# Routing ranks summed on TensorE, a held weight load, later low halves and a last tile finished in halves

**Profiler page.** How to read it: one execution, slowest core, us unless ns; L and a number is a source line. 1 busy time by engine, 2 the same in 40 slices (tenths; PEclk the granted TensorE clock), 3 DMA queues, 4 the chain that set the end, 5 groups by cost and what they waited for, 6 DMA issues and landing times.

```text
span 1031.8 us, 13183 instructions
## 1 busy us (share of the span) xinstructions
PE 897.7 (87%) x4141; PEld 689.4 (67%) x4142; DVE 593.7 (58%) x589; ACT 465.7 (45%) x423; POOL 207.5 (20%) x196
## 2 busy tenths in 40 slices
PE   2687599499464698999999999999995999999997
PEld 2453355255342586888888888888884888887785
DVE  7999999999998899492000004200025445455543
ACT  6998999999995222223222222222222221211220
POOL 3000000100000243332332223432212221122200
PEclk9988889699686699999999999999997999999999
DMA  8413524123147468595222224422255344444411
GB/s 236 143 51 147 188 78 166 66 90 134 38 167 281 148 230 320 184 317 191 81 81 101 82 95 144 155 86 98 83 173 188 137 167 152 154 171 171 169 51 41
DMA packets 50506, 148.45 MB, mean 144 GB/s; under 512 B 15601, under 2 KB 15601, under 8 KB 50289
## 3 DMA queue, kind: packets, MB, share of 16 engines
q1 hardware_dynamic: 32480, 82.73, 23.0%
q0 software_dynamic: 12384, 45.98, 12.9%
q10 hardware_dynamic: 5616, 19.41, 4.7%
HBM read 106.32 MB, written 45.45 MB: 147 GB/s over the span
## 4 chain that ended last, share of the span: by engine, by line
PE 66%; DVE 6%; ACT 3%; issue 3%; DMA 1%; DVEq 0%; POOL 0%; POOLq 0%; ACTq 0%
PE main L1291 57%; PE psg L1291 3%; PE pst L1440 3%; PE pst L1502 1%; DVE qrow L965 1%; DVE wslots L1126 1%; ACT buckets L717 1%; PE psl L1291 1%; DVE buckets L943 1%; ACT buckets L722 1%; DMA tin<-q_dram,toku 1%; DMA tin<-y_dram,slotu 0%; DVEq L1121 0%; PE pst L1385 0%; DVE wslots L1091 0%
## 5 line engine op out<-in xcount | busy, mean ns | idle before, releaser
L1291 PE MATMUL main<-wslots,split 128*128 (+1 forms) x2496 | 589.6, 394 | 4.8 <-DVE wslots L1091 4.2
L1291 PEld LDWEIGHTS main<-wslots,split 128*128 128x128 f32 x2496 | 466.0, 189 | 104.6 <-issue 9.2
L793 ACT COPY yout<-main 128x1024 f32<-128x1024 f32 x36 | 36.5, 1014 | 300.3 <-PE main L1291 300.3
L1291 PE MATMUL main<-raw,stage 128*128 128x512 f32 x288 | 138.5, 638 | 12.8 <-DVE qrow L965 10.6
L1126 DVE CAST wslots<-stage 128x1024 fp32r<-128x1024 f32 x48 | 45.5, 948 | 178.2 <-PE main L1291 175.3
L579 POOL TENSOR_TENSOR split<-gring,split 128x1024 fp32r<-128x1024 f32 x34 | 83.1, 2445 | 255.0 <-ACT gring L787 255.0
L1291 PEld LDWEIGHTS main<-raw,stage 128*128 128x128 f32 x288 | 58.3, 208 | 81.5 <-issue 68.1
L965 DVE COPY_PREDICATED qrow<-mask,buckets 128x2048 f32<-128x2048 uint8 x36 | 89.1, 2475 | 0.4
L717 ACT ACTIVATE buckets<-xa,par 128x2048 int32<-128x2048 f32 x40 | 80.5, 2012 | 0.0
L722 ACT ACTIVATE buckets<-buckets,par 128x2048 f32<-128x2048 int32 x40 | 80.0, 2008 | 0.0
L1137 DVE CAST wslots<-wslots 128x1088 fp32r<-128x1088 f32 x8 | 5.8, 722 | 115.1 <-DMA wslots<-m_dram 115.1
(11 more groups left out here) (218 smaller groups left out, 942.8 us busy)
## 6 DMA issues: line engine op xcount, KB each, us to landing
stage<-in_L_ffn_expert_w SPq DMA_DIRECT2D x48, 512.0 KB, 5.4
y_dram<-yout ACTq DMA_DIRECT2D x36, 512.0 KB, 2.6
q_dram<-qrow SPq DMA_DIRECT2D x8, 1024.0 KB, 4.5
raw<-in_L_ffn_expert_w SPq DMA_DIRECT2D x16, 512.0 KB, 5.2
stage<-in_x SPq DMA_DIRECT2D x16, 512.0 KB, 6.1
out<-yout SPq DMA_DIRECT2D x16, 512.0 KB, 2.6
xa<-in_x SPq DMA_DIRECT2D x7, 1024.0 KB, 5.1
m_dram<-mev POOLq DMA_DIRECT2D x8, 544.0 KB, 3.0
```

Source lines behind the costliest of these rows:

```text
L793: nc.scalar.copy(yout[:, b, :], main[:, b, :]).then_inc(y_out, 1)
L1291: return nc.tensor.matmul(o, l, r, start=start, stop=stop)
```

**Old kernel.**

| what | value |
|---|---|
| median of 3 runs | 1036.37 us (1035.34 to 1037.38) |
| the profiled execution | 1033.76 us, span 1031.8 us |
| TensorE matmul busy | 897.7 us, 87% of the span |
| VectorE busy | 593.7 us, 58% |
| ScalarE busy | 465.7 us, 45% |
| GpSimd busy | 207.5 us, 20% |
| mean granted TensorE clock | 0.935 of full speed |

**Task.**

```python
q = dequantised(x)                       # by 8 thresholds, steps and zero points
logits = q @ gate_w                      # (2048, 8)
topv, topi = top_k(logits, 2)
w = softmax(topv)
x = x + sum over the 2 chosen experts e of w_e * (q @ expert_w[e])
y = x @ W1.T + b1 + scale[a] * (x @ A[a].T) @ B[a].T      # a: one adapter for each 512 rows
hits = softmax(y @ centroids.T / 0.1) > 0.01              # (2048, 64)
query_sel = any(hits, axis=1)
row_sel = any(hits, axis=0)[assignments]
out = x + where(query_sel[:, None] & row_sel[None, :], y @ W2.T + b2, 0)
```

**Change tried.** Four parts. (1) The counts of each expert by tile, their running sum over the tiles and the rank within a tile are summed in PSUM by TensorE, the first 14 tiles ahead of the last two; the running sum over the experts becomes one masked reduction, the shifts and masks become additions and multiplications that round; hotA and hotX come ahead of hotB, which is made in two halves, so that TensorE can begin with the first. (2) The first four loads of expert 2 wait until the first gathered rows have landed. (3) The low halves of the first two tiles come after five chunks of the expert's low part (before: after four and after two); the second tile's rows are turned inside the first tile's product instead of ahead of it. (4) In the last pair the row selection and flag come ahead of the last tile's end, which is computed, added and stored in two halves of 512 columns.

```diff
@@ -428,6 +434,7 @@
 
             sp.wait_ge(setup_T, KC + 2)
             sp.wait_ge(prod, KC + 2)
+            sp.wait_ge(tin_in[0], 16)
             for c in range(RING):
                 fetch(2 * KC + c, c)
...
@@ -476,10 +483,14 @@
                 sp.wait_ge(layer_done, 2 * i + 2)
                 adapter_rows(i + 1)
                 store(2 * i + 1, 1)
-            for b in range(2):
-                store(NT - 2 + b, b)
-            for b in range(2):
-                sp.wait_ge(out_store[b], 16 * NT // 2)
+            store(NT - 2, 0)
+            for h in range(2):
+                sp.wait_ge(half_ready, h + 1)
+                sp.dma_start(out[rows(NT - 1), h * NB:(h + 1) * NB], yout[:, 1, h * NB:(h + 1) * NB]
+                             ).then_inc(half_store, 16)
+            sp.wait_ge(out_store[0], 16 * NT // 2)
+            sp.wait_ge(out_store[1], 16 * (NT // 2 - 1))
+            sp.wait_ge(half_store, 32)
 
 
...
@@ -518,6 +529,7 @@
 
             nc.gpsimd.iota(sc[:, 6, :], [[-1, E]], base=E, channel_multiplier=0, **kw).then_inc(iota_done, 1)
             nc.gpsimd.iota(sc[:, 5, :], [[1, A]], base=0, channel_multiplier=0, **kw).then_inc(iota_done, 1)
+            nc.gpsimd.iota(upto[:, :, :], [[1, E], [-1, E]], base=0, channel_multiplier=0, **kw).then_inc(wide_iota, 1)
             nc.gpsimd.iota(rowB[:, :, :], [[1, P], [0, 2 * NT]], base=0, channel_multiplier=0,
                            **kw).then_inc(wide_iota, 1)
...
@@ -1011,55 +1024,39 @@
                 return V.tensor_tensor(hotC[:, at, :], hot[:, 0, :, :], hot[:, 1, :, :], ALU.add)
 
             dve.wait_ge(gate_out, NT - PAIR)
-            choose(0, NT - PAIR)
+            dve.wait_ge(wide_iota, 3)
+            V.tensor_scalar(upto[:, :, :], upto[:, :, :], 0.0, None, ALU.is_ge)
+            choose(0, NT - PAIR).then_inc(hots_first, 1)
             dve.wait_ge(gate_out, NT)
             choose(NT - PAIR, NT).then_inc(hots_ready, 1)
             V.tensor_tensor(rcol[:, 2, :], rcol[:, 1, :], rcol[:, 0, :], ALU.subtract).then_inc(exp_in, 1)
 
 
-            def scan(a, b, c, n, at):
-
-                shift = 1
-                while shift < n:
-                    V.tensor_copy(at(b, 0, shift), at(a, 0, shift))
-                    chain(V.tensor_tensor(at(b, shift, n), at(a, shift, n), at(a, 0, n - shift), ALU.add))
-                    a, b, c, shift = b, c, b, 2 * shift
-                return a
-
             dve.wait_ge(counted, 1)
-            chain(V.tensor_copy(rbuf[:, 5, :, :], psg[:, 0:P].rearrange("p (t e) -> p t e", e=E)))
-            s = scan(5, 6, 7, NT, lambda buf, lo, hi: rbuf[:, buf, lo:hi, :])
-
-            chain(V.tensor_tensor(rbuf[:, 8, :, :], rbuf[:, s, :, :], rbuf[:, 5, :, :], ALU.subtract))
-            chain(V.tensor_tensor(rbuf[:, 8, :, :], rbuf[:, 8, :, :],
-                                  psl[:, 0:P].rearrange("p (t e) -> p t e", e=E), ALU.add))
-
-            chain(V.tensor_scalar(tint[:, :], rbuf[:, s, NT - 1, :], P - 1.0, None, ALU.add))
-            chain(V.tensor_scalar(tint[:, :], tint[:, :], 7, None, ALU.logical_shift_right))
-            chain(V.tensor_copy(sc[:, 0, :], tint[:, :]))
-            s = scan(0, 1, 2, E, lambda buf, lo, hi: sc[:, buf, lo:hi])
-            ends = sc[:, s, :]
+            chain(V.tensor_scalar(sc[:, 1, :], psg[:, P:P + E], P / 2 - 0.5, 1.0 / P, ALU.add, ALU.mult))
+            chain(V.tensor_scalar(sc[:, 0, :], sc[:, 1, :], ROUND, ROUND, ALU.add, ALU.subtract))
+            chain(V.tensor_tensor(part[:, :, :], sc[:, 0:1, :].broadcast_to((P, E, E)), upto[:, :, :], ALU.mult))
+            ends = sc[:, 2, :]
+            chain(V.tensor_reduce(ends, part[:, :, :], axis=AX.X, op=ALU.add))
             chain(V.tensor_tensor(sc[:, 3, :], ends, sc[:, 0, :], ALU.subtract))
             chain(V.scalar_tensor_tensor(rbuf[:, 9, :, :], sc[:, 3:4, :].broadcast_to((P, NT, E)), float(P),
-                                         rbuf[:, 8, :, :], ALU.mult, ALU.add))
+                                         psg[:, 0:P].rearrange("p (t e) -> p t e", e=E), ALU.mult, ALU.add))
             chain(V.tensor_tensor(rbuf[:, 4:6, :, :], rbuf[:, 9:10, :, :].broadcast_to((P, 2, NT, E)),
                                   rbuf[:, 2:4, :, :], ALU.mult))
             chain(V.tensor_reduce(slots[:, :, :], rbuf[:, 4:6, :, :], axis=AX.X, op=ALU.add))
-            chain(V.tensor_copy(sli[:, :, :], slots[:, :, :]))
-
-            chain(V.tensor_scalar(sli2[:, 0, :, :], sli[:, :, :], 7, None, ALU.logical_shift_right))
-            chain(V.tensor_scalar(sli2[:, 1, :, :], sli[:, :, :], P - 1, None, ALU.bitwise_and))
-            V.tensor_copy(shi[:, :, :], sli2[:, 0, :, :])
-            chain(V.tensor_copy(slo[:, :, :], sli2[:, 1, :, :]))
+            chain(V.tensor_scalar(slin[:, :, :], slots[:, :, :], 0.5 - P / 2, 1.0 / P, ALU.add, ALU.mult))
+            chain(V.tensor_scalar(shi[:, :, :], slin[:, :, :], ROUND, ROUND, ALU.add, ALU.subtract))
+            chain(V.scalar_tensor_tensor(slo[:, :, :], shi[:, :, :], -float(P), slots[:, :, :], ALU.mult, ALU.add))
             n2 = 2 * NT
             flat = lambda a: a.rearrange("p n t -> p (n t)")
-            dve.wait_ge(wide_iota, 2)
-            V.tensor_tensor(hotB[:, :, :], rowB[:, :, :], flat(slo[:, :, :]).unsqueeze(1).broadcast_to((P, P, n2)),
-                            ALU.is_equal)
             chain(V.tensor_tensor(hotA[:, :, :], tileB[:, :, :],
                                   flat(shi[:, :, :]).unsqueeze(1).broadcast_to((P, MT, n2)), ALU.is_equal))
             V.tensor_tensor(hotX[:, :, :], hotA[:, :, :], flat(tok[:, :, :]).unsqueeze(1).broadcast_to((P, MT, n2)),
-                            ALU.mult).then_inc(slots_ready, 1)
+                            ALU.mult)
+            for n in range(2):
+                V.tensor_tensor(hotB[:, :, n * NT:(n + 1) * NT], rowB[:, :, 0:NT],
+                                slo[:, n:n + 1, :].broadcast_to((P, P, NT)), ALU.is_equal
+                                ).then_inc(slots_half, 1)
 
             chain(V.tensor_tensor(mt_cmp[:, :, :], mt_row[:, :].unsqueeze(2).broadcast_to((P, MT, E - 1)),
...
@@ -1075,7 +1072,7 @@
             chain(V.tensor_scalar(mt_par[:, :], mt_exp[:, :], float(SLOT1), None, ALU.mult))
             V.tensor_copy(slotu[:, :, :], slots[:, :, :]).then_inc(tables, 1)
             dve.wait_ge(placed, 1)
-            V.tensor_copy(toku[:, :], psg[:, 0:MT]).then_inc(routed, 1)
+            V.tensor_copy(toku[:, :], psl[:, 0:MT]).then_inc(routed, 1)
 
             V.tensor_scalar(stored[:, 0:1], used[:, :], 1.0, None, ALU.add)
...
@@ -1108,12 +1105,12 @@
             for c in range(KC):
                 dve.wait_ge(zero_hi, c + 1)
                 lower(0, c, raw0[:, c, :])
-                if c == KC // 2 - 1:
+                if c == KC // 2:
                     lower_first(0)
             for c in range(KC):
                 dve.wait_ge(zero_hi, KC + c + 1)
                 lower(1, c, raw1[:, c, :])
-                if c == 1:
+                if c == KC // 2:
                     lower_first(1)
 
...
@@ -1223,6 +1220,29 @@
                 for b in range(2):
                     chain(V.tensor_tensor(cacc[:, :], cacc[:, :], hits[:, b, :], ALU.max))
 
+            def last_result():
+                t = NT - 1
+                dve.wait_ge(out_store[1], 16 * (NT // 2 - 1))
+                dve.wait_ge(x1_kept, NT)
+                for h in range(2):
+                    at = slice(h * NB, (h + 1) * NB)
+                    dve.wait_ge(last_half, h + 1)
+                    V.tensor_tensor(yout[:, 1, at], main[:, 1, at], biasx[:, at], ALU.add).then_inc(half_out, 1)
+                    dve.wait_ge(half_out, h + 1)
+                    V.scalar_tensor_tensor(yout[:, 1, at], yout[:, 1, at], qsel[:, t:t + 1], tile_of(x1, t)[:, at],
+                                           ALU.mult, ALU.add).then_inc(half_ready, 1)
+
+            def row_choice():
+                dve.wait_ge(clu_done, 1)
+                chain(V.tensor_copy(clu[:, :], psl[0:CL, 0:1]))
+                V.tensor_scalar(cselb[:, :], ones[0:CL, :], clu[:, :], 0.5, ALU.mult, ALU.is_gt
+                                ).then_inc(csel_ready, 1)
+
+            def row_flag():
+                dve.wait_ge(rowsel_done, 1)
+                chain(V.tensor_reduce(smx[:, 0, 0:1], main[:, 0, :], axis=AX.X, op=ALU.min))
+                V.tensor_copy(flag[:, :], smx[:, 0, 0:1]).then_inc(flag_ready, 1)
+
             def whole(i, more):
 
...
@@ -1237,10 +1257,14 @@
 
                     V.tensor_copy(caccb[:, :], cacc[:, :]).then_inc(cacc_ready, 1)
                 add(2 * i, 0)
-                result(i, 2 * i + 1, 1)
-                add(2 * i + 1, 1)
                 if more:
+                    result(i, 2 * i + 1, 1)
+                    add(2 * i + 1, 1)
                     low(2 * i + 3, 1)
+                else:
+                    row_choice()
+                    row_flag()
+                    last_result()
 
```

(74 more changed lines are left out.)

**Outcome.** Run time went down by 0.56%.

The changed kernel takes 1029.47 us (median of 8 runs, 1028.53 to 1030.92), the kernel before in the same sessions 1035.34 us (8 runs): 5.87 us less, ratio 0.9944 with a 95% interval of 0.9933 to 0.9954.

A forecast was written before the change was run, and what follows sets the result against it. From the end of routing TensorE is fed by VectorE, so VectorE's gain by 400.90 us moves the end. Gains of 4.9 + 0.3 = 5.2 us, less 0.2 us, gave 1031.4 us, 8 in 10 between 1028.2 and 1035.2.

The forecast's parts named there:

- table and gather 3.8 us earlier: At routing: eleven VectorE operations, 2.9 us in place of 6.30, and no placement wait (0.4 us) bring both 3.8 us earlier.
- The idle time of VectorE: Ahead of the first low half: five chunks of 1.15 us in place of four cut 2.66 us to about 1.5.
- VectorE reaches expert 2 about 4.9 us earlier: On VectorE's way from routing to expert 2: 3.8 us from table and gather plus 1.1 us less idle time.
- TensorE starts 5.7 us earlier, and loses the rest in the wait for expert 3: At TensorE's first tile: about 5.7 us earlier without waiting for the second gather; the lead beyond VectorE's gain is lost.
- The held loads (the first four chunks of expert 2) land long before they are needed: At expert 2's weights: the loads start at about 342 us and land long before VectorE needs them.
- The end, 0.3 us: In the last pair: last half saves about 1.2 us on VectorE, against 1.03 us of selection matmuls; 0.3 us gained.
- The rival, a second gather slowed by the released loads that stalls TensorE: At TensorE's first tile: slots free late, the wait at 400.90 and the end grow, 1038.5 us; slower given 0.05.
- The allowance of 0.2 us for unseen waits: No place named: 0.2 us taken off the summed gain of 5.2 us for waits that could not be seen.

**Why the prediction was right, and where a step was off.**

The forecast was 1031.4 us, 5 us less than before, from a sum of 4.9 us gained by VectorE on the way to the experts' weights and 0.3 us at the end, less 0.2 us for unseen waits. The kernel took 1029.47 us against 1035.34, 5.87 us less (interval of the ratio 0.9933 to 0.9954, that is 4.8 to 6.9 us). Of the 1.9 us by which the time lies below the forecast, 1.0 us is the starting point: the forecast counted from 1036.37 us, the median of the first three runs.

In what follows, stations are counted from VectorE's last choice of experts, just ahead of the changed chain, as executions differ by up to 2 us in when they reach it.

**The main cause is the shorter routing chain.** The prefix scans and integer steps on VectorE took 6.30 us from the first copy of the counts to the next large operation; with the sums on TensorE it is 3.02 us, and the token table (the token of each slot) no longer waits 0.38 us for its placement. The table comes 3.91 us earlier (9.92 us in place of 13.83), the first rows 3.90 us earlier (16.40, 20.30). With the old routing alone put back into the changed kernel, it took 1033.22 us: 3.75 of the 5.87 us were gone, and VectorE ended expert 3's weights 4.03 us later. The step "table and gather 3.8 us earlier" was right. With the new routing alone the table came at 9.90 us and VectorE ended expert 3 3.73 us earlier than before, though the time, 1033.11 us, was only 2.2 us less; its traced execution waited 1.8 us longer than before at the passage to the second layer.

**The idle time of VectorE.** The step was that five chunks in place of four ahead of the first low half cut the idle time of 2.66 us to about 1.5 us. It is 1.53 us. With the low halves and the turning of the second tile's rows put back to their old places it is 2.66 us again, and VectorE ends expert 3 1.20 us later. This is the second share of the gain.

**VectorE reaches expert 2 about 4.9 us earlier.** It was 5.04 us (38.28 and 33.24 us), and 5.42 us by the end of expert 3 (75.21 and 69.79). The fourth tile, expert 3's, waits for that end in both kernels, and TensorE is busy without a gap from 405 to 760 us, so this is the gain that goes on: the last expert tile ends 5.4 us earlier (774.85 in place of 780.27).

**TensorE starts 5.7 us earlier, and loses the rest in the wait for expert 3: missed.** It started 4.31 us earlier (20.52 us, before 24.83). The first low half was ready at 344.43, the first product came at 346.04; the trace puts this wait down to issue, that is, it shows nothing that TensorE waited for. In the program two table values are loaded into registers there (`value_load`); no run timed them alone. The first twelve matmuls then took 5.38 us at a granted clock of 0.50, and the turning of the second tile's rows came in between, so the first tile ended only 3.1 us earlier (360.49 in place of 363.59). TensorE thus reached the fourth tile 3.11 us earlier and did not lose a lead there: its waits in that tile shrank, the first from 3.47 to 1.34 us, as VectorE had gained more than TensorE. The sum stands all the same, since it goes by VectorE.

With the second tile turned ahead of the first product again, TensorE started 0.8 us later, the first tile ended 1.1 us earlier, and VectorE ended expert 3 0.58 us later. So what the start of TensorE by itself is worth was not shown.

**The held loads (the first four chunks of expert 2) land long before they are needed: right.** They were issued from 341.94 us on and landed after 6.9 us (median), while expert 2 begins at 358.76; no wait for them stands there. The forecast gave the hold no term of its own; without it the first rows came 0.85 us later and VectorE's end 0.67 us later, while the time, 1029.72 us, can't be told from 1029.47.

**The end, 0.3 us: right.** From the last pair's turned scores to the end of the span it was 14.81 us and is 14.50. Over all traces it is 14.40 to 14.50 us in the six kernels that finish the last tile in halves, and 14.77 and 14.81 us in the two that do not. The sum counted 1.03 us of selection matmuls as added work; they take 0.60 us in their new place.

**The rival, a second gather slowed by the released loads that stalls TensorE, did not come about.** TensorE turned the second tile's rows behind twelve matmuls without a wait for a DMA in the rows, and the fourth tile's wait ended earlier, not later.

**The allowance of 0.2 us for unseen waits was too small for the passage to the second layer,** as the traces show it. TensorE waits 12.26 us there in place of 11.87, and the 24 matmuls behind it took 8.15 us in place of 7.44, at a mean granted clock of 0.88 in place of 0.90 from 760 to 830 us. After the idle time of 12 us TensorE ran at the lower of its two levels, 1.2 GHz (granted clock 0.50 while it turned the first rows), and stayed there longer (mean granted clock 0.67 in place of 0.74 during these 24 matmuls): the next 24 matmuls of the same shape, at a granted clock of 1.00, took 5.73 and 5.70 us. These two losses make 1.1 us, so of 5.42 us won by the fourth tile and 0.31 us at the end the traced execution keeps 4.6 us. The forecast's gain of 5 us lies between these 4.6 us and the 5.87 us of the medians. Executions differ by 2 us ahead of routing alone, so the medians can lie farther apart than the two traces; how much of the difference between 4.6 and 5.87 us is that was not settled, and that the forecast came as near as it did is in part luck.

A cast of VectorE also shows what stands in its way besides its own work. This is the timeline of the changed kernel, GpSimd and VectorE at expert 2:

```profile
364.04 2.65 POOL L591 TENSOR_TENSOR split<-gring,split 128x1024 fp32r<-128x1024 f32 x1 [7.94 <-ACT gring L799]
364.36 2.88 DVE L1123 CAST wslots<-stage 128x1024 fp32r<-128x1024 f32 x1
...
368.42 0.69 DVE L1123 CAST wslots<-stage 128x1024 fp32r<-128x1024 f32 x1
```

The same cast takes 2.88 us beside the subtraction of GpSimd and 0.69 us without it. The Trainium skill, SBUF — State Buffer, "SBUF: two separate sides", says that GpSimd and VectorE share a pair of ports as an exclusive lock: of a GpSimd operation and a VectorE operation in a mode that uses this pair, the one that starts first has it for its whole length, and the other is blocked. The trace agrees: the cast ends 0.55 us after the subtraction (367.24 and 366.69), somewhat less than the 0.69 us that it takes alone. The kernel before pays this too (2.89 us for the same cast).

**What to carry to other kernels.**

Follow an early gain to the last place where the critical engine still waits for it: here what counted was what VectorE won by the weights of the fourth tile, where TensorE waited for them before and after the change. A chain of small dependent operations is dear by its count (in these rows a step on 8 elements for each partition took 0.20 us from start to start, one on 256 elements 0.46 us), so give sums over tiles to an engine that stands idle, and start them on what is ready. When parts of a change are undone one by one, compare stations in the traces as well as times: the smaller parts moved VectorE's stations by 0.6 to 1.2 us, which the traces tell apart, while executions of one kernel differ by 2 to 5 us, and moving the code alone went with 1.27 us between two medians whose intervals overlap.

**What the runs showed of the hardware.**

A store that ends a stage landed late where an instruction load came just ahead of its data. In three of the eight traces a load of instructions came within 0.5 to 0.6 us after the issue of the last expert tile's store, and this store landed after 3.8, 4.0 and 4.2 us, against 2.6 or 2.7 us in the other five. TensorE's wait at the passage that follows was 13.65 to 13.77 us in these three and 11.66 to 12.45 us in the five. The DMA view from 779 to 785 us of the kernel with low halves and turning as before shows the order, in 40 slices of 0.15 us:

```profile
DMA  0000000050999999993010000000000000000000
GB/s 0 0 0 0 0 0 0 0 109 27 382 382 410 410 410 382 382 382 137 0 27 27 27 27 27 27 27 0 0 0 0 0 0 0 0 0 0 0 0 0
```

Ahead of the store stands a short burst (the load); the store then runs at about 400 GB/s, and has a tail of about 1.2 us at 27 GB/s, about a sixteenth of that. The kernel before has a load there too, but at 784.9 us, when its store, issued at 781.65, had landed; it took 2.6 us. In the kernel where 64 added instructions moved the code, no load met the store, and the store landed after 2.6 us. It looks as if the load shared one of the 16 DMA engines with the store, and that engine worked off its share late; the views don't name the DMA engine of a packet, so this is not shown. Nor is it known how often the load meets the store in the executions that were not traced. The Trainium skill, Runtime: NRT & Kernel Launch, "Instruction fetch mechanics", says that an engine's instructions are refilled in blocks of 16 KiB over a DMA queue and that the cost is mostly hidden; the trace agrees on the size (one load is 0.02 MB). If the load is the cause, it was not hidden here: the store landed 1.2 to 1.6 us later.
